# Weight pieces of twelve blocks in three slots instead of six blocks in six, and a later turn of the wide sums

**Profiler page.** The page is one execution under the profiler, slowest core; times in us unless marked ns, Lnnn a source line. Parts: engine busy times, 40 slices in busy tenths (PEclk is TensorE's granted clock), DMA queues, the critical chain, the costliest instruction groups (busy, mean ns, idle before and its releaser), DMA issues.

```text
span 1202.4 us, 22894 instructions
## 1 busy us (share of the span) xinstructions
PE 1168.6 (97%) x5936; PEld 450.0 (37%) x5936; DVE 1052.8 (88%) x1722; ACT 880.1 (73%) x6505; POOL 572.2 (48%) x607
## 2 busy tenths in 40 slices
PE   6999999999999999999977999999999999999998
PEld 3333343343333334333322333333333333433333
DVE  5988999999988899999976798889999999899970
ACT  0003999979658589998775897687899677678861
POOL 5655555555556555455556555555445555400000
PEclk9999999999999999999999999999999999999999
DMA  7234454344344453544434443344554443241000
GB/s 209 77 90 114 129 144 120 83 105 125 99 98 111 128 111 93 148 102 104 119 83 106 112 127 90 76 96 92 133 113 108 106 135 80 71 99 60 20 1 0
DMA packets 143782, 120.72 MB, mean 100 GB/s; under 512 B 92658, under 2 KB 112642, under 8 KB 143652
## 3 DMA queue, kind: packets, MB, share of 16 engines
q1 hardware_dynamic: 122852, 96.81, 30.0%
q0 software_dynamic: 19200, 19.70, 8.6%
q10 hardware_dynamic: 1600, 2.76, 0.8%
HBM read 81.96 MB, written 0.01 MB: 68 GB/s over the span
## 4 chain that ended last, share of the span: by engine, by line
PE 61%; POOL 16%; DMA 11%; issue 9%; ACT 1%; SPq 0%; ACTq 0%; POOLq 0%
PE ring L878 26%; POOL rows L624 16%; PE z_ps L900 13%; PE ring L883 12%; DMA rows<-tbl,idx_now 9%; PE ring L906 7%; PE ring L910 2%; DMA words<-rows 1%; ACT wide_prod L691 1%; DMA planes<-words 1%; SPq L558 0%; DMA idx_now<-idx 0%; PE ring L859 0%; PE ring L914 0%; ACT e_t L650 0%
## 5 line engine op out<-in xcount | busy, mean ns | idle before, releaser
L624 POOL DMA_INDIRECT rows<-tbl,idx_now x600 | 571.4, 952 | 471.6 <-DMA rows<-tbl,idx_now 310.5
L691 ACT ACTIVATE wide_prod<-wide_prod 128x64 f32<-128x64 f32 x3184 | 760.3, 241 | 35.4 <-DVE wide_prod L772 31.3
L758 DVE TENSOR_TENSOR prod<-ring,e_t 128x512 f32<-128x512 f32 x1048 | 651.4, 682 | 60.3 <-PE ring L878 59.2
L691 ACT ACTIVATION_READ_ACCUMULATOR wide_prod<-wide_prod 128x1 f32 x3184 | 597.1, 188 | 0.0
L878 PE MATMUL ring<-e_t,w 64*128 64x512 f32 x2256 | 559.4, 603 | 14.9 <-ACT e_t L650 8.5
L878 PEld LDWEIGHTS ring<-e_t,w 64*128 64x128 f32 x2256 | 224.5, 186 | 310.3 <-issue 194.7
L772 DVE TENSOR_TENSOR wide_prod<-ring,rows 128x512 f32<-128x512 f32 x472 | 302.4, 683 | 35.3 <-PE ring L883 34.1
L900 PE MATMUL z_ps<-prod,strip 128*32 128x512 f32 x2176 | 264.9, 602 | 0.0
L883 PE MATMUL ring<-w,e_t 64*128 64x512 f32 x944 | 253.0, 606 | 4.4 <-ACT h L700 4.4
L883 PEld LDWEIGHTS ring<-w,e_t 64*128 64x128 f32 x944 | 91.8, 186 | 133.0 <-issue 96.7
L650 ACT ACTIVATE e_t<-planes 128x1024 uint16<-128x1024 uint16 x71 | 81.9, 1165 | 67.6 <-DMA planes<-words 64.9
(11 more groups left out here) (25 smaller groups left out, 70.2 us busy)
## 6 DMA issues: line engine op xcount, KB each, us to landing
w<-weights SPq DMA_DIRECT2D x122, 384.0 KB, 3.6
planes<-words SPq DMA_DIRECT2D x284, 64.0 KB
rows<-tbl,idx_now POOLq DMA_INDIRECT x600, 2.7
w<-w1z SPq DMA_DIRECT2D x14, 256.0 KB
z_t<-tbl SPq DMA_DIRECT2D x10, 224.0 KB
w<-weights SPq DMA_DIRECT2D x8, 256.0 KB
w<-hot_ids ACTq DMA_DIRECT2D x7, 256.0 KB
w<-weights SPq DMA_DIRECT2D x7, 192.0 KB, 3.3
```

The costliest lines, as they stand in the source:

```text
L624: nc.gpsimd.indirect_dma_start(out=fields([tile], slice(slot, slot + 1), t)[:, 0, f, :], out_offset=None, in_=tables[m * 2 + f], in_offset ...
L691: last = nc.scalar.activation(products, products, ACT.Copy, accum_out=z_b[:, h, t, col:col + 1])
L758: nc.vector.tensor_tensor(dst[:, j, :], ring[:, bank, :], e_t[:, k, :], ALU.mult).then_inc(t_free, 1)
```

**Starting point.**

- time, median of 3 runs (lowest to highest): 1202.58 us (1202.58 to 1203.2)
- the profiled execution: time, span: 1204.2 us, 1202.4 us
- TensorE busy: 1168.6 us (97%)
- VectorE busy: 1052.8 us (88%)
- ScalarE busy: 880.1 us (73%)
- GpSimd busy: 572.2 us (48%)
- weight loads of 384 KB, issue to landing: 122, median 3.6 us
- chain that ended last: PE 61%, POOL 16%, DMA 11%, issue 9%

**Task.**

```python
e = jnp.stack([tbl_0[ids[:, 0]], ..., tbl_39[ids[:, 39]]], axis=1)     # (2048, 40, 64)
p = e[:, rowidx]; q = e[:, colidx]                                      # 780 pairs i < j
z = jnp.einsum('bie,fie,bif->bi', p, param, q)                          # param (64, 780, 64)
h = jnp.concatenate([z, dense_ctx], axis=1)                             # (2048, 796)
h = jnp.maximum(h @ W_top1 + b_top1, 0.0)                               # 512
h = jnp.maximum(h @ W_top2 + b_top2, 0.0)                               # 256
y = h @ W_top3                                                          # (2048, 1)
```

**Modification.** The ring of weights keeps its 36 blocks, as three pieces of up to twelve in place of six pieces of up to six. Behind the first load, the second and third are issued when half of the gathers of tile 1 and of tile 2 have landed. A part of the tower's first weights is loaded behind each piece, where it was behind every second. Constants that are counted in pieces (`MLP_BEHIND`, `IDX_BEHIND`, `W1_AGAIN`) follow from `W_SLOTS`. The turn of a half of the wide sums is placed 14 items behind its last wide item, where it was 11.

```diff
-PIECE = 6
-W_SLOTS = 6
+PIECE = 12
+W_SLOTS = 3
...
-TURN_LAG = 11
+TURN_LAG = 14
...
             for piece in range(1, W_SLOTS):
-                half_landed(1 + piece // 2)
+                half_landed(piece)
                 load(piece)
...
-                behind = piece - MLP_BEHIND - 1
-                if 0 <= behind < 2 * ZT and behind % 2 == 0:
-                    load_w1(0, behind // 2)
-                behind = piece - W1_AGAIN
-                if 0 <= behind < 2 * ZT and behind % 2 == 0:
+                if MLP_BEHIND < piece <= MLP_BEHIND + ZT:
+                    load_w1(0, piece - MLP_BEHIND - 1)
+                if W1_AGAIN <= piece < W1_AGAIN + ZT:
                     sp.wait_ge(step_ps, KH1)
-                    load_w1(1, behind // 2)
+                    load_w1(1, piece - W1_AGAIN)
```

**Forecast.** The prediction took TensorE, busy 97% of the span, to set the time. It summed 1202.6 + 1 (start) - 1.5 (earlier turns of tiles) - 0.5 (turns of the wide sums) = 1201.6 us, range 1194 to 1210.

**Effect.** The edit cost 1.1% of the run time.

The changed kernel takes 1215.22 us (1210.1 to 1220.82, 10 runs), the kernel before, measured beside it, 1202.84 us (1196.32 to 1206.09, 10 runs): a ratio of 1.0111, 95% interval 1.0087 to 1.0135. It is slower by 12 to 13 us.

The account below looks back on a forecast made before the run.

Parts of the forecast that it names:

- No wait for weights, since 24 blocks in hand cover 36 us: In the weight ring: at 1.5 us an item, 24 blocks in hand cover about 36 us, so TensorE never waits for weights.
- a wait for weights as the way to a slower time: Beside chunk 2's tile waits: piece freed late by a wide item, TensorE waits 3 to 5 us once or twice; slower 0.33.
- three waits for converted tiles: Just after 600 us, at chunk 2's start: TensorE waits 8.5 us for tiles, out of 12.9 us idle.
- Earlier turns would free the gathers by up to 2 us: SyncE queue: tiles turned a few items earlier could free gather slots earlier, 0 to 2 us; the sum took 1.5 off.
- Three items more for the turn of the wide sums: Turns of the wide sums: the transposes' row holds 0.5 us, so three items more save 0 to 0.5 us.
- The start: First weight load doubled: 384 KB more costs up to 2 us on tables and gathers; the sum added 1 us.

**Why the prediction was wrong.**

**The main cause.** The changed kernel is slower (1215.2 against 1202.8 us, ratio 1.0111), and for more than half of it the cause is that two loads of weights at the start of the second chunk (chunk 1 of 0 to 3) go out too late. TensorE waits 4.2 and 7.1 us for them, and everything that follows the items (the steps of a chunk, 200 in each) comes some 15 us later, among it the turns, which are the transposes by DMA that the SyncE queue issues for each gathered tile: tile 34 is turned at 436.6 us in place of 421.5. With the waits removed, by putting the two loads ahead of the turns or by doing away with the piece of a single block, the ratio fell to 1.0049 and 1.0051 (tile 34 turned at 422.8 and 420.8 us). So these waits and what they bring on are 0.6 of the 1.1%. The loss is not idle time alone: over the two traces of the changed kernel TensorE is busy 1172.4 and 1173.4 us for the 5936 matmuls that took 1168.6 us before, at a mean granted clock of 0.992 and 0.991 against 0.997, and idle 36.4 and 39.4 us against 33.8 us.

**No wait for weights, since 24 blocks in hand cover 36 us: this step of the prediction failed.** TensorE waited 11.3 us for weights. A slot counts, not a block. The last piece of chunk 0 holds one block and fills one slot of three, so the next two pieces could be loaded only 8 and 14 items ahead of their use. The queue also issues the turns of tiles in front of a load, and each turn waits for a gather, 13 us apart: the load for item 212 went out at 333.4 us, for an item that the kernel before reached at about 325 us. I had named a wait for weights as the way to a slower time, with 3 to 5 us once or twice and 1209 us. The kind was right. The reason was another (not a wide item at the end of a piece), the place was another (308 and 331 us, not after 600 us), and 11.3 us were more than I gave it.

**What the waits cost was open in the prediction, and my first theory of it was wrong too.** In the kernel before TensorE stands idle 12.9 us from 600 to 660 us: 8.5 us in three waits for converted tiles, as the prediction says, and 4.4 us that the profile puts down to a step of the tower on ScalarE. Most of both hangs on the gathers (the indirect DMAs by which GpSimd fetches a tile's rows), since 4.8 us were left from 600 to 700 us when one tile's gather was left out. A wait at 330 us can hide in that: with one wait of 10.3 us made in the kernel before, by moving three loads behind two turns, the time was 1203.5 us, a ratio of 1.0016 (0.9994 to 1.0037). Two limits meet there, TensorE's own line and the chain of gathers, and the later one counts. With the gather of one tile left out (13 us of that chain) the old kernel took 1193.1 us and the changed one 1206.9 us: 13.8 us apart. Their traces are 17.3 us apart, of which 9.9 us are idle time and 7.4 us are busy time for the same matmuls, at a mean granted clock of 0.994 against 1.000. So TensorE's line alone puts the changed kernel at about 1207 us (executions from 1203.0 to 1210.0), and the other 8.3 us come from its gathers.

**Earlier turns would free the gathers by up to 2 us, of which the sum took 1.5: the other way round.** The gathers of the changed kernel come late. Over nine traces of eight variants the span is the start of the first gather of tile 51 plus 557.3 to 560.8 us; the old kernel is there at 644.2 us, the changed one at 648.5 and 652.0 us in two traces. In the second, three halves of tiles from 577 to 600 us waited 3.8, 5.1 and 4.3 us for their gathers to land, beside turns and, for the last two, loads of up to 768 KB, where 1.7 to 2.0 us were usual. My reading is that the turns are no longer in step with the gathers once the items are 15 us late, and collide with them at times of their own; this is argued, not shown. Such late landings do not need the larger loads: the kernel before has one of 4.3 us at 510 us, and the old kernel with the 10.3 us wait has three of 3.0 to 4.1 us between 566 and 645 us. What differed there is how far ahead the gathers were when they met them: at tile 45 they were at 561.8 us with that wait and the old pieces, at 566.6 us in the changed kernel, so that tile 51 began at 644.3 us in the one and at 648.5 us in the other. In the changed kernel with the turn of the wide sums taken back they were at 558.9 us in its fastest execution, both waits for weights were there, tile 51 began at 643.2 us, and that execution took 1202.5 us. Why the gathers are further ahead in some kernels than in others stays open.

**Three items more for the turn of the wide sums are worth up to 0.5 us: right by itself.** Moved alone, the ratio was 1.0006 (0.9992 to 1.0021), nothing that shows. Taken back in the changed kernel it gave 1.0070 (1.0040 to 1.0100) against 1.0111 (1.0087 to 1.0135), with five of ten executions at 1202.5 to 1204.8 us, where none of the changed kernel is under 1210 us. The intervals overlap, and whether the turn matters beside the late loads is not settled.

**The start.** I allowed 1 us for the doubled first load. The wait for the first one-hot rows went from 10.8 to 10.3 us, and with the late loads moved ahead of the turns the first tower step begins at 329.4 us, against 329.2 us before: nothing.

**What stays open.** With both the one-block piece and the later turn undone the ratio was 1.0033 (1.0016 to 1.0050). So pieces of twelve cost some 0.3% more, by 768 KB loads that slow gathers or by loads that come too few items ahead elsewhere; no run here tells these apart. One row speaks for the first: in the seven traces with pieces of twelve the gathers of tile 18 begin at 189.3 to 191.5 us, in the four with pieces of six at 186.4 to 188.1 us, though the tower's weights are loaded at other times there as well.

**What to carry to other kernels.**

When a ring of buffers is cut into fewer, larger pieces at the same total size, look for the piece that is nearly empty: it takes a whole slot, and the lead of the next pieces has to be counted from the item that frees their slot, not from the blocks in hand. In a queue that works in order, a load behind an operation that waits for something else has that wait as its own lead time. And before pricing a new wait, ask whether a later stage already waits for another chain: if it does, the wait is hidden up to that amount, and what counts is whether it pushes that other chain.

**What the runs showed of the hardware that I had not expected.**

After a wait of 7.1 us TensorE's granted clock was 0.50 from 335 to 340 us, the 1.2 GHz level throughout, and 0.65 from 340 to 345 us, that level for part of the time, and four matmuls of one line took 2.08 us in place of 1.13; after the wait of 4.2 us it was 0.83 over 10 us. The Trainium skill, "TensorE: Matmul & The Clock Gate", section "What's actually happening", describes the gate as letting an active TensorE run at full rate and an idle one at half; these rows agree. Some of the 7.4 us of busy time between the two kernels with one tile's gather left out can be this.

A gather's landing differs with what stands beside it: 1.65 to 1.96 us of waiting around 590 us where the queue is in step with the gathers, 4.25 us at 510 us in the kernel before, beside four loads of 256 to 384 KB and a turn, and 5.11 us in the changed kernel beside loads of 448 and 768 KB and a turn.
